# A recommender tower on one core: products by sample in six blocks, the layers a tile later, and three more pairs of tiles with a second table picked by one-hot products

### Which function is being tuned?

```python
# B = 2048 samples, 27 tables of 1,000 to 125,000 rows x 128, W_top1 (3823, 512), W_top2 (512, 256), W_top3 (256, 1)
e = jnp.stack([tbl_0[ids[:, 0]], ..., tbl_26[ids[:, 26]]], axis=1)        # (B, 27, 128)
interactions = jnp.einsum('bfd,bgd->bfg', e, e)
z = jnp.concatenate([e.reshape(B, -1), interactions[:, _TRIU_I, _TRIU_J]], axis=1)   # 3456 + 351
h = jnp.concatenate([z, dense_ctx], axis=1)                               # + 16
h = jnp.maximum(h @ W_top1 + b_top1, 0.0)
h = jnp.maximum(h @ W_top2 + b_top2, 0.0)
y = h @ W_top3
```

### Which lines change?

- The four bursts of products by sample become six blocks (6, 6, 5, 5, 5 and 5 of the 32 sample positions); two run in the tile's own step and four in the next, one between every two chunks.
- The extras' transposition and products stay in the next tile's step, at its end; relu, the transposition and the second layer move into the step after that.
- On VectorE, the transposition by sample moves from before chunk 3 to before chunk 5.
- In the first tile four pairs of weight blocks are split before the first chunk, instead of two, and all later pairs come sooner.
- The second table is picked in seven of eight pairs instead of four, and its table is split in tile 1; SyncE fetches side rows in seven tiles instead of six (tile 15 is new). That leaves 395 gathers.
- The first ids for picking are loaded by SyncE behind the eighth pair of weights, and no longer by ScalarE at the start.
- The last tile's order is rewritten.

In the diff, only signatures (`prev, n` becoming `tile`) are changed where functions are left out.

```diff
 
 PICKED = [7, 2]
-SECOND = [2, 4, 6, 7]
+SECOND = [1, 2, 3, 4, 5, 6, 7]
 GATHERED = [f for f in range(FEATURES) if f not in PICKED] + PICKED[:1]
...
-BURSTS = 4
-
-SIDE_TILES = [3, 5, 7, 9, 11, 13]
+
+BLOCKS = [6, 6, 5, 5, 5, 5]
+assert sum(BLOCKS) == P // 4
+
+SIDE_TILES = [3, 5, 7, 9, 11, 13, 15]
 SIDE = PICKED_AT - 1
 SIDE_BUFFERS = 2
 SIDE_IDS_AT_ONCE = 16
 TABLE_AFTER = 7
+TABLE_SPLIT_AFTER = (1, 3)
...
+EARLY = 4
+
+
 def weights_after(q):
 
-    return {NQ - 2: [LATE - 2], NQ - 1: [LATE - 1]}.get(q, range(2 * q + 2, 2 * q + 4))
+    return {4: [LATE - 2], 5: [], 6: [LATE - 1]}.get(q, range(EARLY + 2 * q, EARLY + 2 * q + 2))
...
-    tables = picked_in(pair)
+    tables = picked_in(pair)[::-1]
...
+            def load_first_pick_ids():
+                sp.dma_start(pick_ids_sb[1][:, :], pick_ids[1, 0].partition_broadcast(P)).then_inc(pick_ids_loaded[1], 16)
...
                 if j == TABLE_AFTER:
+                    load_first_pick_ids()
                     load_table(1)
...
-                    extras_hi(prev, n)
-                    relu1(prev, n)
-                    h1_hi(prev, n)
+                    relu1(tile_of(n - 2))
+                    h1_hi(tile_of(n - 2))
+                    extras_hi(prev)
+                    relu1(prev)
+                    h1_hi(prev)
                     return
+
+                done = tile_of(n - 2) if n >= 2 else None
                 if n == 0:
-                    load_pick_ids(0, 1)
-                    split_weights(0)
-                    split_weights(1)
+                    for j in range(EARLY):
+                        split_weights(j)
                 for q in range(NQ):
-                    if prev is not None and q == NQ - 1:
-                        h1_hi(prev, n)
+                    if done is not None and q == 1:
+                        relu1(done)
                     embedding_hi(tile, q)
-                    if prev is not None and q == 4:
-                        extras_hi(prev, n)
-                    if prev is not None and q == 5:
-                        relu1(prev, n)
+                    if n == TILES - 1 and q == NQ - 2:
+                        extras_hi(prev)
+                    if done is not None and q == 0:
+                        extras_hi(done)
+                    if done is not None and q == 2:
+                        h1_hi(done)
...
-                    if n == 2 and q == 3:
+                    if (n, q) == TABLE_SPLIT_AFTER:
                         split_table(0)
...
-                    last_layers(tile_of(prev.t - 1))
-                    products_by_sample(prev, n)
-                    extras(prev, n)
-                    extras_lo(prev, n)
-                    h1_lo(prev, n)
+                    h1_lo(tile_of(n - 2))
+                    last_layers(tile_of(n - 2))
+                    products_by_sample(prev)
+                    extras(prev)
+                    extras_lo(prev)
+                    h1_lo(prev)
                     last_layers(prev)
                     return
+
+                done = tile_of(n - 2) if n >= 2 else None
                 if n == 0:
-                    split_weights(0)
-                    split_weights(1)
+                    for j in range(EARLY):
+                        split_weights(j)
                 for q in range(NQ - 1):
-                    if prev is not None and q == 3:
-                        products_by_sample(prev, n)
-                        extras(prev, n)
+                    if prev is not None and q == 5:
+                        products_by_sample(prev)
+                        extras(prev)
                     embedding_lo(tile, q)
-                    if prev is not None and q == 4:
-                        extras_lo(prev, n)
+                    if done is not None and q == 0:
+                        extras_lo(done)
+                    if n == TILES - 1 and q == NQ - 2:
+                        extras_lo(prev)
+                    if done is not None and q == 2:
+                        h1_lo(done)
                     embedding_raw(tile, q)
                     if q == 0 and tile.parity == 1 or picks_taken_after(tile, q):
                         pick_raw(tile)
                     if picks_taken_after(tile, q):
                         pick_halves_lo(tile.pair)
-                    if n >= 2 and q == 0:
-                        last_layers(tile_of(n - 2))
+                    if done is not None and q == 4:
+                        last_layers(done)
...
-                if prev is not None:
-                    h1_lo(prev, n)
...
-                    if pair >= 1 and k == picked_in(pair)[0]:
+                    if pair >= 1 and k == 1:
...
-                each = BLOCK32 // BURSTS
-                for s in range(burst * each, (burst + 1) * each):
+                for s in range(sum(BLOCKS[:burst]), sum(BLOCKS[:burst + 1])):
                     for c in range(P // BLOCK32):
                         e = embT[tile.parity][:, BLOCK32 * c + s, :]
                         last = nc.tensor.matmul(gram[BLOCK32 * c:BLOCK32 * c + FEATURES, s, 0:FEATURES],
                                                 e, e, start=True, stop=True)
-                if burst == BURSTS - 1:
+                if burst == len(BLOCKS) - 1:
                     last.then_inc(gram_ready, 1)
...
-            def last_chunks(tile, prev, n):
-
-                multiply_rows(tile, NQ - 2, end=1)
-                products(tile, 0)
-                products(tile, 1)
-                second_layer(prev, n)
-                products(tile, 2)
-                products(tile, 3)
-                multiply_rows(tile, NQ - 2, first=1)
-                multiply_rows(tile, NQ - 1)
-
             def step(tile, prev, n):
                 if tile is None:
-                    transpose_extras(prev, n)
-                    multiply_extras(prev, n)
-                    transpose_h1(prev, n)
-                    second_layer(prev, n)
                     return
+
+                done = tile_of(n - 2) if n >= 2 else None
                 if prev is None:
                     transpose_rows(tile, 0)
                     transpose_rows(tile, 1)
-                following = tile_of(n + 1)
-                for q in range(NQ if n < TILES - 1 else NQ - 2):
+                for q in range(NQ - 2 if n < TILES - 1 else NQ - 4):
                     multiply_rows(tile, q)
                     for pair, k, part, count in hots_in(tile, q):
                         pick_rows(pair, k, part, count)
-                    if q == NQ - 1:
-                        multiply_picks(tile)
-                    if prev is not None:
-                        if q == 0:
-                            products(prev, 2)
-                        if q == 1:
-                            products(prev, 3)
-                        if q == 3:
-                            multiply_extras(prev, n)
-                        if q == 5:
-                            second_layer(prev, n)
-                    if q >= NQ - 2:
-                        products(tile, q - (NQ - 2))
-                        transpose_rows(following, q - (NQ - 2))
-                    else:
-                        if n == TILES - 1 and q == NQ - 3:
-
-                            multiply_picks(tile)
-                        transpose_rows(tile, q + 2)
-                    if prev is not None and q == 2:
-                        transpose_extras(prev, n)
-                    if prev is not None and q == 4:
-                        transpose_h1(prev, n)
+                    if done is not None and q == 2:
+                        second_layer(done)
+                    if prev is not None and q < 4:
+                        products(prev, 2 + q)
+                    transpose_rows(tile, q + 2)
+                    if done is not None and q == 0:
+                        transpose_h1(done)
                 if n == TILES - 1:
-                    last_chunks(tile, prev, n)
+                    last_chunks(tile, prev)
+                    return
+                following = tile_of(n + 1)
+                multiply_rows(tile, NQ - 2)
+                for pair, k, part, count in hots_in(tile, NQ - 2):
+                    pick_rows(pair, k, part, count)
+                products(tile, 0)
+                transpose_rows(following, 0)
+                if prev is not None:
+                    transpose_extras(prev)
+                multiply_rows(tile, NQ - 1)
+                multiply_picks(tile)
+                if prev is not None:
+                    multiply_extras(prev)
+                products(tile, 1)
+                transpose_rows(following, 1)
+
+            def last_chunks(tile, prev):
+
+                multiply_rows(tile, NQ - 4)
+                products(prev, 5)
+                multiply_rows(tile, NQ - 3)
+                transpose_rows(tile, NQ - 2)
+                transpose_rows(tile, NQ - 1)
+                transpose_extras(prev)
+                multiply_picks(tile)
```

(90 more changed lines are left out.)

3 lines of the change are left out of this document (1 added, 2 removed).

### What did one profiled run look like?

How to read it: one execution, slowest core, us unless ns; L and a number is a source line. 1 busy time by engine, 2 the same in 40 slices (tenths; PEclk the granted TensorE clock), 3 DMA queues, 4 the chain that set the end, 5 groups by cost and what they waited for, 6 DMA issues and landing times.

```text
span 535.9 us, 16901 instructions
## 1 busy us (share of the span) xinstructions
PE 504.4 (94%) x6440; PEld 414.2 (77%) x6440; DVE 264.1 (49%) x524; ACT 120.5 (22%) x215; POOL 381.7 (71%) x409
## 2 busy tenths in 40 slices
PE   0688999999999999999999999999999999999985
PEld 0566887778878888888888888788887888888874
DVE  2686644546354463536535452544636265354431
ACT  3894221211112111111211111121112112111111
POOL 5777777777777777777777777777777777777700
PEclk9999999999999999999999999999999999999999
DMA  7786232222222222222222223222232222222100
GB/s 265 234 263 196 54 76 56 53 57 57 62 58 56 53 56 77 56 54 57 56 63 57 57 54 74 57 56 54 57 76 54 56 57 53 53 55 57 51 7 2
DMA packets 19676, 39.47 MB, mean 74 GB/s; under 512 B 8038, under 2 KB 10860, under 8 KB 19596
## 3 DMA queue, kind: packets, MB, share of 16 engines
q0 software_dynamic: 12864, 26.37, 18.7%
q1 hardware_dynamic: 5004, 10.45, 5.9%
q10 hardware_dynamic: 1728, 1.57, 1.6%
HBM read 38.36 MB, written 0.01 MB: 72 GB/s over the span
## 4 chain that ended last, share of the span: by engine, by line
PE 81%; POOL 11%; issue 4%; DMA 3%; ACT 0%; DVE 0%; POOLq 0%; DVEq 0%
PE acc L657 18%; PE acc L661 18%; PE acc L658 18%; POOL rows L351 11%; PE trans L653 9%; PE gram L726 8%; DMA rows<-table,ids_sb 2%; PE picks L675 2%; PE picks L676 2%; PE misc L657 1%; PE misc L764 1%; PE misc L661 1%; PE misc L658 1%; PE misc L742 1%; DMA ids_sb<-ids 1%
## 5 line engine op out<-in xcount | busy, mean ns | idle before, releaser
L351 POOL DMA_INDIRECT rows<-table,ids_sb x402 | 380.9, 948 | 125.8 <-issue 120.4
L657 PE MATMUL acc<-w_hi,emb_hi 128*128 128x512 f32 x408 | 172.4, 423 | 0.0
L533 DVE TENSOR_TENSOR emb_lo<-trans,emb_hi 128x512 fp32r<-128x512 f32 (+2 forms) x112 | 71.8, 641 | 188.4 <-ACT emb_hi L402 188.4
L658 PE MATMUL acc<-w_lo,emb_hi 128*128 128x512 f32 x408 | 161.9, 397 | 2.0 <-issue 2.0
L661 PE MATMUL acc<-w_hi,emb_lo 128*128 128x512 f32 x408 | 162.3, 398 | 0.0
L402 ACT CAST emb_hi<-trans 128x512 fp32r<-128x512 f32 (+2 forms) x112 | 61.5, 550 | 338.7 <-PE trans L653 331.4
L661 PEld LDWEIGHTS acc<-w_hi,emb_lo 128*128 128x128 f32 x408 | 77.3, 189 | 19.1
L658 PEld LDWEIGHTS acc<-w_lo,emb_hi 128*128 128x128 f32 x408 | 77.9, 191 | 16.1 <-issue 2.4
L653 PE MATMUL trans<-ident,rows 128*128 128x128 f32 x402 | 66.6, 286 | 23.5 <-DMA rows<-table,ids_sb 22.9
L657 PEld LDWEIGHTS acc<-w_hi,emb_hi 128*128 128x128 f32 x408 | 77.7, 190 | 13.5
L524 DVE COPY embT<-trans 128x512 f32<-128x512 f32 (+2 forms) x112 | 72.6, 648 | 12.5 <-PE trans L653 12.5
(11 more groups left out here) (63 smaller groups left out, 341.3 us busy)
## 6 DMA issues: line engine op xcount, KB each, us to landing
side_rows<-table SPq DMA_DIRECT2D x768, 0.5 KB
w_raw<-weights SPq DMA_DIRECT2D x16, 512.0 KB, 4.9
rows<-table,ids_sb POOLq DMA_INDIRECT x402
pick_ids_sb<-pick_ids ACTq DMA_DIRECT2D x12, 128.0 KB, 3.6
table_raw<-picked SPq DMA_DIRECT2D x2, 512.0 KB, 6.9
ids_sb<-ids SPq DMA_DIRECT2D x1, 195.0 KB, 4.1
b_sb<-b SPq DMA_DIRECT2D x1, 128.0 KB, 5.5
w_sb<-w SPq DMA_DIRECT2D x1, 128.0 KB, 6.6
```

Of the source, the lines that this page charges most:

```text
L351: nc.gpsimd.indirect_dma_start(rows[:, f, :], None, tables[f], bass.IndirectOffsetOnAxis(ap=ids_sb[:, tile.t * GATHERS + f:tile.t * GATHER ...
L533: nc.vector.tensor_tensor(emb_lo[b][:, :width], trans[b][:, :width], emb_hi[b][:, :width].bitcast(F32), ALU.subtract).then_inc(lo_ready, 1)
L657: nc.tensor.matmul(into, hi, weight_hi, start=first, stop=False)
L658: nc.tensor.matmul(into, hi, weight_lo, start=False, stop=False)
```

### What were the times without the change?

| | |
|---|---|
| median of 3 runs | 540.62 us (539.72 to 540.98) |
| the profiled execution | 537.51 us, span 535.9 us |
| mean granted clock of TensorE | 0.997 |
| TensorE busy | 504.4 us (94%) |
| GpSimd busy | 381.7 us (71%) |
| VectorE busy | 264.1 us (49%) |
| ScalarE busy | 120.5 us (22%) |
| gathers on GpSimd | 402, 948 ns each on record |
| one-hot passes (128x256) | 192, about 280 ns each on record |
| products by sample (128x27) | 4096 instructions, 192 ns each on record |

### Did it help?

The kernel now needs 0.57% more time.

The changed kernel takes 542.92 us (median of 5 runs, 541.62 to 544.14) against 539.72 us for the kernel before on the same chip (538.18 to 540.98); the ratio is 1.0057, with a 95% interval of 1.0035 to 1.0079. It is slower by about 3.1 us.

A forecast was written before the change was run, and what follows sets the result against it. The prediction took TensorE to set the pace from about 130 us, with GpSimd's gathers nearly as full. Terms -1 + 3.3 - 3 + 1.5 - 3 = -2.2 us gave about 538.4 us, shaded to 537.5, range 530.5 to 542.5.

The forecast's parts named there:

- smaller blocks give back waits for issue, -3 us in twelve tiles: Products by sample: blocks of 40 to 48 instructions instead of 64 give back up to 0.5 us a tile, half counted.
- rows between the blocks save 3 us: Last tile: rows between smaller blocks remove 2.05 us of issue idle behind two double bursts and shorter gaps, about 3 us.
- 48 more one-hot passes cost TensorE 3.3 us, fewer gathers give 1 us: Picks: added passes less six transposes cost TensorE +3.3 us after 127 us; seven gathers fewer on GpSimd give -1 us before.
- TensorE sets the pace from 130 us on: From about 130 us: TensorE busy 30.00 of 30 us in the window shown, GpSimd almost as full.
- The start is neutral: First tile: four weight pairs split at once neither gain nor cost, because gathers bound the first 42 us.
- The new order waits 1.5 us for the relu or VectorE: Tile order: less time before the first layer's relu, and VectorE's transposition right ahead of a chunk, +1.5 us in all.

### Why was the prediction wrong: the new order costs TensorE more in every tile and at the end than it gives back?

The prediction was 537.5 us against a measured 542.92, with faster at 0.68; the kernel is slower by 0.57% (interval 0.35% to 0.79%).

**The main cause** is the new order of TensorE's work: six blocks of products a tile, the layers a tile later, and the rewritten last tile. With everything changed except the start, the kernel took 545.38 us (ratio 1.0103); with nothing changed but the picks it took 538.78 us (0.9999). What lies between the two is that order, and it costs about 1%, 5.6 us by the ratios and 6.6 us by the medians. The new start hides 2.5 us of it. The prediction gave the order -4.5 us (-3 for smaller blocks, +1.5 for new waits, -3 for the end).

Two parts of the order were taken back. With four blocks instead of six, and the last tile's blocks run together as before, the kernel took 540.22 us (1.0021), 1.2 us by the ratio above the kernel with the picks alone, and that with a start worth 2.5 us. So by this estimate 3 to 4 of the 5.6 to 6.6 us lie in what was left: the layers a tile later, the new places of the blocks, and VectorE's later transposition. That part was never tried alone.

Where it goes is seen when the spans are cut at two markers, ScalarE's split of chunk 3 in tile 3 and in tile 15 (us):

| kernel | up to tile 3 | tile 3 to tile 15 | from there to the end | span |
|---|---|---|---|---|
| before | 125.4 | 376.4 | 34.1 | 535.9 |
| before, with the picks alone | 126.1 | 377.9 | 31.6 | 535.5 |
| changed, start of before | 126.7 | 381.7 | 36.0 | 544.4 |
| changed | 123.5 | 381.3 | 37.5 | 542.3 |
| changed, second table in four pairs | 125.7 | 378.8 | 38.8 | 543.3 |
| changed, four blocks | 123.6 | 380.3 | 38.1 | 542.0 |
| changed, blocks run together at the end | 123.4 | 381.3 | 35.5 | 540.2 |
| changed, four blocks, other rows behind them | 123.5 | 380.6 | 34.0 | 538.1 |

**The middle: +3.4 us for the same passes.** Between the markers no wait of TensorE for another engine or a DMA is recorded, except 0.6 us in the kernel before. All rows but "before" and "second table in four pairs" do the same 900 passes for gathered rows, 72 for picked ones and 184 one-hot passes. Sums of the times from one start to the next (us):

| kernel | products by sample | all other work | sum |
|---|---|---|---|
| before, with the picks alone (four bursts) | 37.7 | 340.2 | 377.9 |
| changed (six blocks) | 37.3 | 343.8 | 381.3 |
| changed, four blocks, other rows behind them | 39.5 | 341.1 | 380.6 |

The step "smaller blocks give back waits for issue, -3 us in twelve tiles" failed here. Against the kernel before with the picks, 0.3 us was given back inside the blocks and 3.6 us was lost around them. With all else of the change in place, six blocks instead of four save 2.2 us inside (37.3 against 39.5) and cost 2.7 us around them (343.8 against 341.1): the gain that the prediction counted on exists, and the edges of the blocks take all of it. A block has a price that doesn't shrink with it: 40 instructions last 0.47 us and 64 last 0.66 to 0.67, 8 ns for each, so about 0.14 us comes once per block. And it has a price at its edges, which the prediction didn't look at: a chunk of twelve passes takes 2.98 us when a block follows and 2.88 us when anything else does; four transposes take 0.41 us behind a block and 0.35 us elsewhere. That is 0.16 us a block, so two more blocks a tile should cost 0.3 us at their edges, 3.8 us in twelve tiles by this estimate. The waits for issue in bursts of 64 were real (0.79 to 0.82 us on average, 0.67 at the least), but there was less to win in them than two more blocks cost.

The number of blocks is the smaller part of the middle: going back to four of them takes 0.7 of the 3.4 us away, and 2.7 us stay.

The Trainium skill, "Runtime: NRT & Kernel Launch", section "Instruction fetch mechanics", says that fetching is mostly hidden by the pace of issue; the waits for issue behind dense small products here, up to 2.05 us, don't look hidden, though no run shows that they are fetches.

**The end: work that was pushed there.** Behind the marker in tile 15 the changed kernel still has the second layer of tile 13, 1.5 us, and two blocks of tile 14, 1.2 us with their edges; in the kernel before both were done by then. Such a shift must be paid back by an earlier arrival, and isn't. Up to tile 3, gathered rows set the pace: with the start of before, the changed order reaches the marker in tile 3 at 126.7 us, and the old order, which has done 2.7 us more of TensorE's work by then, reaches it at 126.1 us. The prediction took "the layers a tile later" for a change of waits only. With four blocks, all done by the marker, and the other rows of chunk 5 behind the last of them, the kernel took 540.22 us, 2.7 us less than the changed one, and 1.8 us less than with the same end and six blocks (541.98 us, 1.0053; the intervals overlap at their edges).

**The end: "rows between the blocks save 3 us" saved nothing.** With the blocks of the last tile run together again, as in the kernel before, the changed kernel took 541.98 us, the same within the intervals. The gap of 2.05 us behind the products, on which the term rested, was one event of one execution: the kernel before with only the picks changed has the same order there, 0.33 us of wait inside the products and none behind them. What the new end brought is an uncovered wait. Two rows instead of four stand behind the last block, 1.4 us, while VectorE needs 2.4 us for its transposition and copies. TensorE waits 1.05 us for it, 0.57 us more for ScalarE a little later, and then the granted clock falls, to 0.78 of full speed as the mean of 4 us; the passes start 0.43 us apart instead of 0.23, which is 1.6 us of the profiled execution. With four blocks and the new end the wait is 2.0 us, the clock goes to 0.50 and stays there, and the time is 544.46 us, against 540.22 with the wait covered and the clock at 1.00. The fall doesn't come each time: the one execution of the four-block kernel with a mean clock of 1.000 took 541.20 us, the changed kernel with the start of before has the same 1.05 us of wait and keeps a clock of 1.00, and the median execution of the changed kernel, 542.92 us, has 1.000 as well.
**"48 more one-hot passes cost TensorE 3.3 us, fewer gathers give 1 us": no cost is seen in the times.** Put alone into the kernel before, the picks took 538.78 us, ratio 0.9999, which leaves room for -1.3 to +1.2 us and not for the +2.3 us of the two terms. The term that was too small is the 1 us for the gathers. With the picks taken back from the changed kernel (541.85 us, ratio 1.0043), the marker in tile 3 comes 2.2 us later, since TensorE waits longer for gathered rows (22.9 against 19.4 us in all; its clock is at half for a while there too, 89.1 to 92.6 us); the stretch between the markers is 2.5 us shorter; and the marker in tile 15 comes at the same time, 504.5 against 504.8 us. The prediction read "TensorE sets the pace from 130 us on" as slack in the gathers, but early in the kernel TensorE waited for them. On the kernel before, the traces show this exchange less well: with the picks the marker in tile 3 comes 0.7 us later and the middle takes 1.5 us more, and most of the 2.5 us that the end is shorter is the gap of 2.05 us that this execution doesn't have.

**"The start is neutral": it gives 2.5 us.** With the start of before the changed kernel took 545.38 instead of 542.92 us (1.0103 against 1.0057; the intervals overlap a little), and its trace reaches the marker in tile 3 3.2 us later. The prediction looked at the splitting of weights only. GpSimd's first gather starts at 2.75 us instead of 5.15 us, because the first ids, 13 KB, land 1.7 us after their issue instead of 4.1. What the change took from beside them is ScalarE's load of 128 KB; the start's edits weren't tried one by one. The gathers start 1.25 us apart from there on, each behind the one before, so the whole chain moves forward.

**"The new order waits 1.5 us for the relu or VectorE": it doesn't.** In the steady tiles TensorE has no such wait. Only the 1.05 us for VectorE in the last tile is of this kind.

**The sum.** From the kernel before with the picks to the changed one, the spans differ by 6.8 us: -2.6 up to tile 3, +3.4 in the middle, +5.9 at the end (2.7 of work pushed there, 1.6 of the clock, 1.05 of the wait, about 0.5 not assigned). The kernels' times differ by less, 3.1 us by their ratios: one profiled execution is the slowest of its five and the other among the fastest of its ten, and the clock doesn't fall in each execution. How the 3.1 us divide over the three stretches is known only as far as these single traces are typical.

**What stays open.** With four blocks the middle still takes 2.7 us more than in the kernel before with the picks: 1.9 us inside the bursts, which wait longer for issue in their new places (0.82 against 0.79 us on average), and 0.8 us around them. Why issue is later there isn't shown. The layers a tile later were not tried by themselves, so their 1.5 us at the end rest on the markers, and what they cost in the steady tiles isn't known. Nor was VectorE's transposition moved back alone.

### What carries over to other kernels?

When one engine is busy all the time, count what a reordering adds to it at every boundary, not only what it removes in gaps: measure start to start across the boundary, with and without the neighbour in question. A single long gap in one trace should be found in a second one before a term is built on it. And a deeper pipeline moves work to the end; it pays only if the time that it frees at the start can be used. Where another engine sets the pace there, look at what starts that engine's chain, here a small load of ids beside a larger one.

### What did the runs show of the hardware?

- A block of small products (128x27) costs 0.14 us once, 8 ns for each instruction, about 0.10 us at the switch from a 512-column pass, and 0.06 us at the switch to transposes.
- A 13 KB load of ids landed 1.7 us after its issue, and 4.1 us when ScalarE issued a 128 KB load at about the same time (4.4 us in the run that put that back).
- 1.05 to 2.0 us without work, followed by another 0.57 us, came ahead of a fall of TensorE's granted clock to half in three of four traces; in the four traces with only the 0.57 us it stayed at full speed through the last pass. In the changed kernel the fall cost 1.6 us; in the four-block kernel, where it lasted to the end, executions with it took 543.8 to 544.9 us and the one without it 541.20 us. In the ten executions of the changed kernel with fewer picks, a mean clock of 0.984 went with 544.6 and 545.1 us, and 0.991 to 0.999 with 539.5 to 542.3 us.
